# Sparse attention's values made for three tiles at once, and placed by transfers

## The diff under test

The chosen tokens are stored once. For each batch of three tiles (the last has two), one set of products makes the values on up to 99 partitions, and ScalarE copies them to a buffer `vs0`. Two transfers for each tile, issued on the SP queue, put the even heads' columns on partitions 0 to 32 and the odd heads' on 33 to 65 of `vm0`, in pieces of 16 floats. `vm0` holds six tiles, and GpSimd fills it with zeros once, in turn 13. VectorE's masking is gone. Three semaphores (`hb0`, `hb1`, `hb2`) become one.

```diff
-        vm0 = cut(arena_a, at, [2 * KK, 5, D])
+        vm0 = cut(arena_a, at, [2 * KK, 2 * K_TILES, D])
...
-        xsT = cut(arena_b, at, [128, T, DC, 2 * KK])
+        xsT = cut(arena_b, at, [128, DC, T * KK])
+        vs0 = cut(arena_b, [B_SIZE - 2 * D], [K_TILES * KK, 2, D])
...
+        BATCHES = -(-T // K_TILES)
+        vm0_count = lambda k: 16 * 2 * sum(min(K_TILES, T - j * K_TILES) for j in range(k % 2, k + 1, 2))
...
+            def v0_out(k):
+                sp.wait_ge(s["vs0"], k + 1)
+                if k == 0:
+                    sp.wait_ge(s["vm0"], 1)
+                if k >= 2:
+                    sp.wait_ge(s["pv0"], (k - 1) * K_TILES)
+                for i in range(min(K_TILES, T - k * K_TILES)):
+                    rows = slice(i * KK, (i + 1) * KK)
+                    for j in range(2):
+                        sp.dma_start(vm0[j * KK:(j + 1) * KK, k % 2 * K_TILES + i, :].rearrange(
+                            "p (n j d) -> p n j d", j=2, d=HD)[:, :, j, :],
+                            vs0[rows, k % 2, :].rearrange("p (n j d) -> p n j d", j=2, d=HD)[:, :, j, :]
+                        ).then_inc(s_vm0[k % 2], 16)
+            v0_out(0)
+            v0_out(1)
             sp.wait_ge(s["quant"], 4)
             matrix(wqkv_l, wqkv2, "w2nd")
             matrix(wo_l, wo2, "w2nd")
+            v0_out(2)
+            v0_out(3)
...
+            def clear_v(n):
+                g.memset(vm0, 0.0).then_inc(s["vm0"], 1)
...
-            def vm0_(t):
-                dve.wait_ge(s["kv"], t + 1)
-                if t == 0:
-                    dve.wait_ge(s["h0"], N_H0 * T)
-                if t >= 5:
-                    dve.wait_ge(s["pv0"], t - 4)
-                v.tensor_tensor(vm0[:, t % 5, :].rearrange("p (n j d) -> p n j d", j=2, d=HD),
-                                ps[0:2 * KK, 1, 0:D].rearrange("p (n j d) -> p n j d", j=2, d=HD),
-                                C("pair0", 2 * KK).unsqueeze(1).unsqueeze(3).broadcast_to([2 * KK, PAIRS, 2, HD]),
-                                ALU.mult).then_inc(s["vm0"], 1)
...
-                a.copy(xsT[:, t, :, :].rearrange("p c (n k) -> p c n k", n=2),
-                       rows_of(7, DC, 64, KK).unsqueeze(2).broadcast_to([128, DC, 2, KK])).then_inc(s["xs"], 1)
+                a.copy(xsT[:, :, t * KK:(t + 1) * KK], rows_of(7, DC, 64, KK)).then_inc(s["xs"], 1)
+            def v0_(t):
+                if t % K_TILES:
+                    return
+                k, n = t // K_TILES, min(K_TILES, T - t)
+                act.wait_ge(s["kv"], k + 1)
+                act.wait_ge(s["kb0"], k + 1)
+                if k >= 2:
+                    act.wait_ge(s_vm0[k % 2], vm0_count(k - 2))
+                a.copy(vs0[0:n * KK, k % 2, :], ps[0:n * KK, 1, 0:D]).then_inc(s["vs0"], 1)
...
             def kv_(t):
-                n = min(K_TILES, T - t)
-                pe.wait_ge(s["xs"], t + n if t % K_TILES == 0 else t + 1)
-                if t >= 1:
-                    pe.wait_ge(s["vm0"], t)
-                    pe.wait_ge(s["kb0"], (t - 1) // K_TILES + 1)
...
+                if t % K_TILES:
+                    return
+                k, n = t // K_TILES, min(K_TILES, T - t)
+                pe.wait_ge(s["xs"], t + n)
+                if k >= 1:
+                    pe.wait_ge(s["vs0"], k)
...
                 for c in range(DC):
-                    last = m_.matmul(ps[0:2 * KK, 1, 0:D], xsT[:, t, c, :], wv0[:, c, :], start=(c == 0), stop=(c == DC - 1))
+                    last = m_.matmul(ps[0:n * KK, 1, 0:D], xsT[:, c, rows], wv0[:, c, :], start=(c == 0), stop=(c == DC - 1))
...
             def pv0(t):
                 pe.wait_ge(s["PT0"], t + 1)
-                pe.wait_ge(s["vm0"], t + 1)
+                pe.wait_ge(s_vm0[t // K_TILES % 2], vm0_count(t // K_TILES))
```

More of the change, by code:

```diff
@@ L256, in vit_tower @@
         names = """cst ident vec row rowb pos wproj w0 w1raw w2raw wl1 mrow w2nd wlast brows brow bcol stored
-            pool_set cast g2 posb colsum bp0 gw gwc absum bias_ps bias hb0 hb1 hb2 gamps thr low quant bsplit
+            pool_set cast g2 posb colsum bp0 gw gwc absum bias_ps bias hb gamps thr low quant bsplit
             st1 rs1 tr1 xT1 pj z tn rs2 zn h0
             ln_stats0 ln_stats1 ln_stats2 ln_stats3 ln_scale0 ln_scale1 ln_scale2 ln_scale3 xn0 xn1 xn2 xn3 T2 xT2 hidp hid imp vE G rank gx xs
-            q kv q0 kb0 vm0 S0 smx0 ex0 sum0 pn0 pt0 PT0 pv0 oT0 op0 h4
+            q kv q0 kb0 vm0 vs0 S0 smx0 ex0 sum0 pn0 pt0 PT0 pv0 oT0 op0 h4
             T5 xhi xlo w1a w1b ra rb hi half w2 h5
@@ L270, in vit_tower @@
         s_vrep = [sem(f"vrep{i}") for i in range(3)]
+        s_vm0 = [sem(f"vm0_{i}") for i in range(2)]
         N_ST1, N_RS1, N_Z, N_RS2, N_H0, N_LNA, N_LNR, N_VE, N_RANK, N_SUM, N_RANK9 = \
@@ L546, in low_, with add_row @@
                                 ALU.is_lt).then_inc(s["low"], 1)
-            def add_row(t, bias, made, n, read, name):
+            def add_row(t, bias, made, n, read, layer):
                 if t == 0:
@@ L553, in add_row @@
                 pool.wait_ge(s[read], t + 1)
-                g.tensor_tensor(h[:, t, :], h[:, t, :], bias, ALU.add).then_inc(s[name], 1)
+                g.tensor_tensor(h[:, t, :], h[:, t, :], bias, ALU.add).then_inc(s["hb"], 1)
             def pn0(t):
@@ L568, in augment @@
                 g.tensor_copy(xa[:, a:b, MASK_AT:TOKEN_AT], maskrow[:, n:n + 1, :].broadcast_to([R, b - a, S])).then_inc(s["aug"], 1)
+            def clear_v(n):
+                g.memset(vm0, 0.0).then_inc(s["vm0"], 1)
             def clear(n):
-                pool.wait_ge(s["kv"], T)
+                pool.wait_ge(s["kv"], BATCHES)
                 g.memset(qTm[:], 0.0).then_inc(s["qz"], 1)
@@ L588, in pn7 @@
                 g.tensor_tensor(p3, p3, spread(sm7[:, t % 2, 2, :], 2, [R, H, S]), ALU.mult).then_inc(s["pn7"], 1)
-            sweep((pn7, AT_ATT1 + 3), (rope_sum, AT_QKV + 3), (lambda t: add_row(t, B2, "brow", 16 * N_B + 16, "xn1", "hb1"), AT_FFN + 4),
-                  (lambda t: rsqrt(t, "st1", N_ST1, "rs1", N_RS1), 0), (constants, 1, 1), (h0, 3),
+            sweep((pn7, AT_ATT1 + 3), (rope_sum, AT_QKV + 3), (lambda t: add_row(t, B2, "brow", 16 * N_B + 16, "xn1", 1), AT_FFN + 4),
+                  (lambda t: rsqrt(t, "st1", N_ST1, "rs1", N_RS1), 0), (constants, 1, 1), (h0, 3), (clear_v, 13, 1),
                   (lambda t: rsqrt(t, "z", N_Z, "rs2", N_RS2), 2), (ln_scale(0), AT_CHOICE),
                   (pn0, AT_ATT0 + 4), (low_, 14, 4), (ln_scale(1), AT_FFN - 1),
-                  (lambda t: add_row(t, BO, "bias", 1, "xn0", "hb0"), AT_ATT0 + 3), (clear, AT_QKV, 1),
+                  (lambda t: add_row(t, BO, "bias", 1, "xn0", 0), AT_ATT0 + 3), (clear, AT_QKV, 1),
                   (augment, AT_FFN + 1, 2), (vm7_, AT_ATT1 + 3), (ln_scale(3), AT_ROUTE), (ln_scale(2), AT_QKV - 1),
-                  (lambda t: add_row(t, BP, "bias", 1, "xn2", "hb2"), AT_QKV + 3))
+                  (lambda t: add_row(t, BP, "bias", 1, "xn2", 2), AT_QKV + 3))
             for i in range(2):
@@ L723, in kb0 @@
                 n = min(K_TILES, T - t)
-                dve.wait_ge(s["kv"], t + 1)
+                dve.wait_ge(s["kv"], t // K_TILES + 1)
                 if t == 0:
@@ L770, in residual @@
                 dve.wait_ge(s[on], t + 1)
-                dve.wait_ge(s[f"hb{layer}"], t + 1)
+                dve.wait_ge(s["hb"], layer * T + t + 1)
                 v.tensor_tensor(h[:, t, :], src, h[:, t, :], ALU.add).then_inc(s[name], 1)
@@ L863, in _ @@
             sweep((rope, AT_QKV + 3), (gw_v, 0, 1),
-                  (lambda t: residual(t, 0, ps[0:R, 7, 0:D], "op0", "h4"), AT_ATT0 + 7), (kb0, AT_ATT0 + 1), (vm0_, AT_ATT0 + 1),
+                  (lambda t: residual(t, 0, ps[0:R, 7, 0:D], "op0", "h4"), AT_ATT0 + 7), (kb0, AT_ATT0 + 1),
                   (n1, 0), (centre, 0, 1), (z, 2),
@@ L1076, in relu_ @@
                     act.wait_ge(s["q"], (T + 1) // 2)
-                    act.wait_ge(s["kv"], T)
+                    act.wait_ge(s["kv"], BATCHES)
                 if t >= 1:
@@ L1123, in _ @@
                   (lambda t: norm(t, 0), AT_CHOICE + 1), (q0, AT_ATT0 + 1),
-                  (xs_, AT_CHOICE + 6), (lambda t: probsT(t, PT0, 2 * KK, 4, "pt0", "pv0", "PT0"), AT_ATT0 + 5),
+                  (xs_, AT_CHOICE + 6), (v0_, AT_ATT0 + 1), (lambda t: probsT(t, PT0, 2 * KK, 4, "pt0", "pv0", "PT0"), AT_ATT0 + 5),
                   (xT2_, AT_CHOICE + 1), (hid, AT_CHOICE + 2), (lambda t: exps(t, pr0, "smx0", "ex0"), AT_ATT0 + 3),
@@ L1299, in kv_ @@
             def kv_(t):
-                n = min(K_TILES, T - t)
-                pe.wait_ge(s["xs"], t + n if t % K_TILES == 0 else t + 1)
-                if t >= 1:
-                    pe.wait_ge(s["vm0"], t)
-                    pe.wait_ge(s["kb0"], (t - 1) // K_TILES + 1)
[L1305 to L1311, removed]
+                if t % K_TILES:
[4 more added lines that the diff above has]
+                    pe.wait_ge(s["vs0"], k)
```

(12 more changed lines are left out.)

## What the kernel has to compute

```python
# _L0_attn_ref: x is [32, 37, 256], 16 heads of 16, k = int(37 * 0.3) = 11
Q = (x @ wq.T + bq).reshape(B, S, H, hd).transpose(0, 2, 1, 3)
K = (x @ wk.T + bk).reshape(B, S, H, hd).transpose(0, 2, 1, 3)
V = (x @ wv.T + bv).reshape(B, S, H, hd).transpose(0, 2, 1, 3)
h = jnp.maximum(x @ wi1.T + bi1, 0.0)
importance = (h @ wi2.T + bi2)[..., 0]
_, top_idx = jax.lax.top_k(importance, k)
...
attn = jax.nn.softmax(scores, axis=-1)          # over the 11 chosen tokens
out = jnp.einsum('bhqk,bhkd->bhqd', attn, V)
return out.transpose(0, 2, 1, 3).reshape(B, S, D) @ wo.T + bo
```

## The kernel as it stood

| | before |
|---|---|
| median of 3 runs | 352.83 us (347.49 to 352.94) |
| the profiled execution | 349.44 us, its span 346.5 us |
| TensorE busy | 310.3 us, 90% |
| VectorE busy | 236.0 us, 68% |
| GpSimd busy | 175.1 us, 51% |
| ScalarE busy | 151.4 us, 44% |
| chain that ended last | TensorE 49%, VectorE 27%, GpSimd 12%, issue 6%, ScalarE 4% |

### One profiled run, no edit

How to read it: one execution, slowest core, us unless ns; L and a number is a source line. 1 busy time by engine, 2 the same in 40 slices (tenths; PEclk the granted TensorE clock), 3 DMA queues, 4 the chain that set the end, 5 groups by cost and what they waited for, 6 DMA issues and landing times.

```text
span 346.5 us, 7378 instructions
## 1 busy us (share of the span) xinstructions
PE 310.3 (90%) x2649; PEld 247.9 (72%) x2649; DVE 236.0 (68%) x636; ACT 151.4 (44%) x400; POOL 175.1 (51%) x281
## 2 busy tenths in 40 slices
PE   8897998989789988989999999999999988858965
PEld 8675887768667766879988566667777856537754
DVE  2969699358986687847775436756656897976820
ACT  3225775233134344835554444565666643210330
POOL 0488877329552246614463434686766648410021
PEclk9999999599899999999999899999999998969999
DMA  7999500000030000000000012111111112181000
GB/s 218 259 314 275 138 4 2 13 1 2 0 123 0 2 3 0 3 0 2 3 1 2 13 42 56 37 39 41 43 39 45 41 28 68 40 274 34 0 11 11
DMA packets 16984, 19.29 MB, mean 56 GB/s; under 512 B 4457, under 2 KB 14263, under 8 KB 16950
## 3 DMA queue, kind: packets, MB, share of 16 engines
q1 hardware_dynamic: 16854, 18.64, 19.3%
q0 software_dynamic: 96, 0.20, 0.2%
HBM read 16.25 MB, written 2.56 MB: 54 GB/s over the span
## 4 chain that ended last, share of the span: by engine, by line
PE 49%; DVE 27%; POOL 12%; issue 6%; ACT 4%; DMA 1%; SPq 0%; DVEq 0%; POOLq 0%; ACTq 0%
PE ps L1444 6%; PE ps L1416 5%; PE ps L1472 3%; PE ps L1402 3%; PE ps L1373 3%; POOL rs L488 3%; PE ps L1345 3%; PE ps L1447 3%; PE ps L1162 3%; PE ps L1490 2%; PE ps L1296 2%; PE ps L1210 1%; POOL arena_a L577 1%; POOL rs L487 1%; DMA vec<-in_vectors 1%
## 5 line engine op out<-in xcount | busy, mean ns | idle before, releaser
L487 POOL TENSOR_SCALAR rs<-mv 111x1 f32<-111x1 f32 x66 | 18.0, 273 | 83.5 <-DVE mv L625 67.7
L488 POOL TENSOR_TENSOR rs<-rs,mhalf 111x1 f32<-111x1 f32 x66 | 39.8, 603 | 5.5
L1210 PE MATMUL ps<-folded,arena_a 128*111 128x256 f32 x132 | 30.4, 380 | 0.0
L801 DVE TENSOR_TENSOR arena_a<-ps,cst 111x512 f32<-111x512 f32 x11 | 7.6, 691 | 30.3 <-PE ps L1447 30.3
L577 POOL TENSOR_TENSOR arena_a<-arena_a 111x512 f32<-111x512 f32 x11 | 13.9, 1267 | 25.3 <-DVE arena_a L804 25.3
L554 POOL TENSOR_TENSOR h<-h,row 111x256 f32<-111x256 f32 x33 | 26.0, 790 | 0.0
L1210 PEld LDWEIGHTS ps<-folded,arena_a 128*111 128x111 f32 x132 | 22.3, 176 | 4.4
L1402 PE MATMUL ps<-xhi,w1q 128*128 128x224 f32 (+1 forms) x96 | 22.8, 283 | 2.2 <-ACT hhi L1086 1.7
L772 DVE TENSOR_TENSOR h<-ps,h 111x256 f32<-111x256 f32 x33 | 13.8, 419 | 15.4 <-PE ps L1416 7.6
L1444 PE MATMUL ps<-wqkv,arena_a 128*111 128x512 f32 x44 | 23.1, 650 | 0.0
L1119 ACT ACTIVATE early<-ps,cst 128x111 f32<-128x111 f32 x88 | 22.8, 388 | 0.0
(11 more groups left out here) (245 smaller groups left out, 834.8 us busy)
## 6 DMA issues: line engine op xcount, KB each, us to landing
arena_a<-in_patches SPq DMA_DIRECT2D x10, 336.0 KB, 9.9
wide<-v_hbm SPq DMA_DIRECT2D x22, 96.0 KB
v_hbm<-v SPq DMA_DIRECT2D x11, 96.0 KB, 1.7
wide<-in_W1T SPq DMA_DIRECT2D x1, 1024.0 KB, 12.1
wide<-in_W2T SPq DMA_DIRECT2D x1, 1024.0 KB, 15.7
wide<-in_w1f SPq DMA_DIRECT2D x1, 1024.0 KB, 5.9
wide<-in_w2f SPq DMA_DIRECT2D x1, 1024.0 KB, 8.3
out<-h SPq DMA_DIRECT2D x10, 96.0 KB
```

Of the source, the lines that this page charges most:

```text
L487: l(g.tensor_scalar(rs[:, t, 0:1], mv[:, t, 1:2], LN_EPS, None, ALU.add))
L488: l(g.tensor_tensor(rs[:, t, 1:2], rs[:, t, 0:1], mhalf[0:R, :], ALU.pow), shift)
L1210: last = m_.matmul(ps[0:R, 2 + t % 2, 0:D], pT[:, t % 2, c, 0:R], gW[:, c, :], start=(c == 0), stop=(c == PC - 1))
```

## Measured

The edit cost 3.2% of the run time.

The changed kernel took 359.26 us in the median of five runs (357.16 to 360.07), the kernel before, timed beside it, 351.18 us (347.02 to 352.94). The ratio is 1.032, with a 95% interval of 1.028 to 1.036. A second timing on another chip gave 357.38 us against 348.35 us, a ratio of 1.025 (1.012 to 1.038).

What follows compares the result with a forecast made beforehand. The prediction took VectorE to set the pace up to 100 us and TensorE from 100 to 120 us. From 352.8 us it took 4.5 us of savings and added 0.5 us: 348.8 us, between 344.5 and 353.0 us.

Steps and rivals of the forecast that it cites:

- four copies on ScalarE, which has 40% load there: Added work on ScalarE in the stretch from 100 to 120 us, listed in the sum without any charge.
- The sum's first term: Values' product for four batches instead of eleven tiles: 6.0 us less TensorE work, 2.6 us counted in its bound stretch.
- The rule that work removed from a full engine shortens its stretch: VectorE paces up to 100 us, TensorE from 100 to 120 us; each removal counts only in its own stretch.
- The sum's second term: VectorE's masking removed, about 4.4 us over eleven tiles; five tiles of the VectorE-bound stretch counted, 1.9 us.
- the row that shows VectorE nearly full: Profile row cited for the stretch up to 100 us: VectorE busy 12.56 of 13 us, TensorE 10.20.
- The charge for the zero fill: GpSimd's fill of 1,536 columns, at most 4.3 us, charged 0.5 us because GpSimd waited for its threshold there.
- The sentence on the other side: Fill delays GpSimd's normalisations 4.3 us, third batch's transfers stall products 3 us: 355.6 us; slower by over 2%, chance 0.07.
- The 352.8 us that the forecast started from: Time of the whole kernel before the change, from which the forecast subtracted its savings and added its charge.

## Afterwards

### Why the prediction was wrong

The kernel got 3.2% slower (359.26 us; ratio 1.028 to 1.036) where 348.8 us was forecast, a gain of 1%, with a range that ended at 353.0 us.

**The main cause.** ScalarE's new copy of the batch's values stands, in ScalarE's order of work, ahead of the copy that empties the turned probabilities out of PSUM, and waits for VectorE's keys, which come behind TensorE's projection and VectorE's residual. At two of the four batches it holds up the probabilities' copy, and TensorE, which needs the emptied banks, stands idle for 2.93 and 2.65 us, waits that the kernel before did not have. The evidence is two-sided. With that one copy moved behind the probabilities' copy, and the transfers, the fill and the batched product kept, the kernel took 349.43 us, 1.001 of the kernel before. With nothing but such a wait and a small copy added to the kernel before, it took 358.24 us, 1.020 (1.012 to 1.027). After each gap the granted clock fell to the lower of its two levels (1.2 instead of 2.4 GHz): in the changed kernel TensorE idled for 2.93 us up to 112.0 us, and the window from 114 to 116 us is at 0.50; it idled for 2.65 us up to 130.2 us, and the window from 132 to 136 us is at 0.50. From 110 to 150 us the mean was 0.83 with the copy ahead and 1.00 with it behind. Between the two orders, with the same work, the stretch from the first values' product to the feed-forward block's first product took 77.9 and 68.1 us in the profiled executions: 3.8 us of the difference is idle time of TensorE and 6.0 us is busy time, that is, the slower clock. That is how 5.6 us of waits became a loss of 10 us (359.3 and 349.4 us).

**The step that failed: "four copies on ScalarE, which has 40% load there".** The prediction priced the new copies by ScalarE's load and so at nothing. Their busy time is indeed nothing, 0.37 us each. What counts is what the engine does while it waits for the copy's operand, and what stands behind it. The prediction did not look at the place of the copy in ScalarE's order, nor at its wait for the keys; in the changed kernel ScalarE stood 14.9 us before its four new copies.

**The sum's first term, 2.6 us of TensorE's work.** The size of the removed work was right, 28 records fewer and about 6 us. The 2.6 us that were counted of it did not show in the time. The rule that work removed from a full engine shortens its stretch took the clock as given. With the copy out of the way the kernel was as fast as before and no faster, with a mean clock of 0.946 against 0.961 in the profiled executions. From 90 to 110 us it had 0.66 against 0.91: at either full or half speed those are 2 x 0.25 x 20 = 10 us more at half speed, in which TensorE loses 5 us of full-speed work, against 6 us saved. With the copy out of the way and 5.2 us of unread products put back the clock from 90 to 110 us was 0.91, the stretch from the first values' product to the feed-forward block took the same 68.1 us, and the whole kernel 350.7 us instead of 349.4. That profile is of the execution with the highest clock of eleven, though (0.965, the other ten 0.946 to 0.953), so that the lower load as the cause of the longer stay is likely and not shown. The Trainium skill, "TensorE: Matmul & The Clock Gate", section "Terms", gives the penalty of time spent at the lower level as that time multiplied by one minus the passed share of pulses, a half here; by that rule 10 us cost 5 us, and the changed kernel agrees with it roughly: in the same stretch, at a clock of 0.80 instead of 0.97, the 27 us more at the lower level would cost 13.6 us, an estimate by that page, against 11.6 us that busy time shows.

**The sum's second term, 1.9 us of VectorE's masking.** It brought nothing that can be seen. With the new copy out of the way, TensorE's idle time in that stretch was 10.7 us against 7.9 us before: it waited 5.0 us instead of 4.2 us for GpSimd's scaling of the probabilities, and 2.2 us instead of 1.0 us for VectorE's importances. So part of the time taken off TensorE turned into waits for the other engines' chain from softmax to probabilities. That the masking's time was lost in the same way is argued and was not tested by itself. The count was high too: five maskings up to 100 us were counted, but the chain that ended last holds four from 72 us to there (73.97, 83.04, 90.45 and 96.08 us), 1.5 us together, and the row that shows VectorE nearly full starts only at 87 us.

**The charge for the zero fill, 0.5 us, and the transfers.** The fill took 1.37 us, against the 4.3 us that bounded it, and ended 8.8 us before GpSimd's next work that waited. The 22 transfers cost 0.82 us each on the issuing queue and delayed nothing that shows: with the transfers, and so the first attention's values, left out, the kernel took 361.12 us, no less than with them. The sentence on the other side (late transfers and the fill, 355.6 us) had the direction with the wrong mechanism, and both of its parts fell.

**The base.** The 352.8 us that the forecast started from was the median of three executions; thirteen executions beside the experiments had a median of 348.9 us. So the 349.43 us of the kernel with the copy moved lies near the forecast of 348.8 us by luck: it is no gain, where the forecast was one of 1%.

**What is open.** How much of the loss is the clock's and how much is the gaps' own is a reading of profiled executions. What ate the gain is open in part: the lower clock with less work and the longer waits for GpSimd and VectorE both bear on it. The two runs with work put back point the same way, but the one with the copy still ahead of the probabilities' (355.84 us, ratio 1.011 to 1.029) overlaps the change's second timing (1.012 to 1.038). Why the lower level lasted from 93 to 106 us with the reduced work, and only from 91 to 94 us before, is not explained beyond the comparison of loads.

### What to carry to other kernels

A small instruction on a lightly loaded engine is priced by its wait and by what stands behind it in that engine's order, not by its busy time: before adding one, ask when its last operand comes and what else the engine owes in that turn, and put it behind that. A reader of a PSUM bank that has to wait for another engine's read of it, as here ScalarE's copy for VectorE's keys, inherits that engine's lateness. And work removed from TensorE may be paid back in its clock, as it seems here (0.66 instead of 0.91 from 90 to 110 us); compare the granted clock of the stretch before counting the saving.

### What the runs showed of the hardware

The granted clock has a large hand in times that otherwise look like noise. Thirteen executions of the kernel before had clocks of 0.951 to 0.965 and times of 352.10 to 346.98 us, the time falling as the clock rises.

Idle gaps of TensorE of 2.93 and 2.65 us, in stretches where the clock was 1.00, were followed by stays of 3.4 and 6.8 us at the lower level, worked out from windows of 2 us. Without the two gaps the clock from 110 to 150 us was 1.00 instead of 0.83.

A saving of 6 us on TensorE went with a longer stay at the lower level: mean clock 0.66 over 20 us in each of three kernels that had the reduced work, and 0.91 to 0.93 in each of four that had all or nearly all of it, by one profiled execution of each.

A transfer of 33 partitions by 128 floats in pieces of 16 floats occupied the issuing queue for 0.82 us, so six of them, one batch, took 5 us; the 22 transfers brought 6,050 packets more (23,034 against 16,984), and slowed nothing here.
